# A language-model layer on eight cores: first quarters of the attention weights ahead of the gather, variance by a Gram matrix, and new orders on four engines

**Profiler page.** One profiled execution on the slowest core, in us unless ns is written; L12 is line 12 of the kernel. 1 busy time (PEld: TensorE's weight loads), 2 busy tenths in 40 slices (PEclk: granted clock), 3 DMA queues, 4 the chain that ended last, 5 costly groups with the idle time before them and its releaser, 6 DMA issues.

```text
span 130.1 us, 2070 instructions; the slowest of 8 cores (128.1 to 130.1 us)
## 1 busy us (share of the span) xinstructions
PE 109.0 (84%) x641; PEld 68.6 (53%) x641; DVE 75.3 (58%) x167; ACT 72.5 (56%) x217; POOL 82.8 (64%) x88
## 2 busy tenths in 40 slices
PE   0059999999889865999779996789999999799990
PEld 0047657463444322544444444454689888678860
DVE  2041254826679896677987997731553366694302
ACT  0130134693869919769678984822095578765400
POOL 2510030249679997756999999977999999305000
PEclk9999999999999998559999999999999999999999
DMA  3354999999999999999999506560601700000202
GB/s 25 84 134 131 226 272 331 341 295 320 280 302 307 292 328 317 320 315 292 248 307 353 203 27 158 131 200 0 161 0 26 215 5 0 0 0 3 81 0 81
DMA packets 14486, 23.13 MB, mean 178 GB/s; under 512 B 1440, under 2 KB 6560, under 8 KB 14476
## 3 DMA queue, kind: packets, MB, share of 16 engines
q1 hardware_dynamic: 9004, 14.25, 37.1%
q0 software_dynamic: 4704, 8.73, 24.8%
q10 hardware_dynamic: 768, 0.03, 0.3%
HBM read 22.48 MB, written 0.52 MB: 177 GB/s over the span
## 4 chain that ended last, share of the span: by engine, by line
PE 64%; DVE 12%; POOL 7%; ACT 6%; issue 4%; DMA 4%; SPq 1%; ACTq 0%; DVEq 0%; POOLq 0%
PE scores L701 8%; PE bank L741 6%; PE bank L677 5%; ACT probs L404 5%; PE scores L757 4%; PE scores L758 4%; DMA emb_w<-tok_b 4%; PE bank L773 4%; PE bank L774 4%; PE bank L758 3%; PE bank L757 3%; PE scores L657 3%; POOL w_lo L337 3%; PE bank L709 3%; PE scores L677 3%
## 5 line engine op out<-in xcount | busy, mean ns | idle before, releaser
L404 ACT ACTIVATE probs<-scores,neg_max 128x256 f32<-128x256 f32 x64 | 29.5, 481 | 8.7 <-DVE neg_max L512 7.7
L337 POOL TENSOR_TENSOR w_lo<-w,w_hi 128x512 fp32r<-128x512 f32 (+1 forms) x24 | 28.3, 1200 | 0.0
L512 DVE TENSOR_REDUCE neg_max<-scores 128x4 f32<-128x1024 f32 x16 | 19.3, 1219 | 7.7 <-PE scores L701 7.7
L701 PE MATMUL scores<-k_split,q_all 64*128 64x512 f32 x64 | 19.1, 677 | 4.9 <-ACT probs L404 4.6
L523 DVE SCALAR_TENSOR_TENSOR probs<-probs,ratio 128x256 f32<-128x256 f32 x32 | 19.0, 634 | 0.4
L331 POOL TENSOR_TENSOR ratio<-sums,minus_one 128x2 f32<-128x2 f32 x16 | 12.2, 762 | 9.6 <-ACT probs L404 9.4
L404 ACT ACTIVATION_READ_ACCUMULATOR probs<-scores,neg_max 128x1 f32 x64 | 13.7, 214 | 0.0
L409 ACT ACTIVATE d_t<-bank 128x512 f32<-128x512 f32 x16 | 9.6, 602 | 4.7 <-PE bank L709 4.7
L709 PEld LDWEIGHTS bank<-ident,probs 128*128 128x128 f32 x64 | 8.0, 156 | 8.1 <-issue 4.5
L709 PE MATMUL bank<-ident,probs 128*128 128x128 f32 x64 | 11.5, 302 | 0.9 <-ACT d_t L409 0.7
L757 PE MATMUL scores<-w_lo,q_t 128*128 128x512 f32 (+1 forms) x28 | 11.1, 398 | 0.0
(11 more groups left out here) (144 smaller groups left out, 209.8 us busy)
## 6 DMA issues: line engine op xcount, KB each, us to landing
w<-w_t SPq DMA_DIRECT2D x4, 1024.0 KB, 21.4
w_hi<-w_t POOLq DMA_DIRECT2D x4, 1024.0 KB, 18.0
weights<-w_t SPq DMA_DIRECT2D x3, 768.0 KB, 25.6
w<-w_t SPq DMA_DIRECT2D x2, 768.0 KB, 30.4
w_hi<-w_t POOLq DMA_DIRECT2D x2, 768.0 KB, 34.7
w_hi_a<-w_t POOLq DMA_DIRECT2D x2, 768.0 KB, 6.0
weights<-wq_t SPq DMA_DIRECT2D x2, 512.0 KB, 6.7
weights<-wk_t SPq DMA_DIRECT2D x2, 512.0 KB, 6.7
```

The costliest lines, as they stand in the source:

```text
L337: pool.tensor_tensor(low, raw, high.bitcast(F32), ALU.subtract).then_inc(lo_ok, 1)
L404: activation(probs[:, n % SLOTS, a, :], b[0][:, a * T:(a + 1) * T], ACT.Exp, bias=neg_max[:, n, a:a + 1], accum_out=sums[:, n, a:a + 1]).t ...
L512: vec.tensor_reduce(neg_max[:, 2 * n:2 * n + 2, :].rearrange("p u a -> p (u a)"), scores[n % 2][:, :].rearrange("p (a t) -> p a t", a=4), ...
L701: last = matmul(b[s][:, :], q_all[rows, c, y, i * P:(i + 1) * P], k_split[rows, c, :, :].rearrange("p a t -> p (a t)"), start=True, stop=True)
```

**Old kernel.**

| | before |
|---|---|
| timed runs, us | 131.59, 132.93, 134.11 (median 132.93) |
| profiled execution, span of the slowest core, us | 130.1 (cores 128.1 to 130.1) |
| TensorE busy | 109.0 us, 84% |
| VectorE / ScalarE / GpSimd busy | 75.3 / 72.5 / 82.8 us |
| mean granted clock, die 0 / die 1 | 0.973 / 0.974 |
| DMA | 23.13 MB, mean 178 GB/s |
| wk, wq halves, issue to landing | median 6.7 us |

**Task.**

```python
h = (emb[x] @ W + b) * sqrt(512)                 # 75 -> 512
# differential attention on layernorm(h): 16 heads, two 16-wide halves each
p1, p2 = softmax(q1 @ k1.T / 4), softmax(q2 @ k2.T / 4)
attn = p1 @ v - lambda_full * (p2 @ v)
attn = attn * rsqrt(mean(attn ** 2) + 1e-5) * subln_weight * (1 - LAMBDA_INIT)
h = h + attn @ Wo.T
# feed-forward on layernorm(h), 512 -> 2 x 1408 -> 512, inputs of both products rounded to 8-bit steps
x1, x3 = split(quant(x) @ w13.T)
inner = rmsnorm(relu(x1) ** 2 * x3) * norm_w
h = h + quant(inner) @ w2.T
```

**Patch.** The quantities computed are the same. wq and wk are loaded and multiplied in three column pieces (128, 128, 256); the first piece of each is asked for before the gather. The variance of a row is now its quadratic form in the Gram matrix of the centred embedding (GR, YV), summed with epsilon on VectorE; one power serves both tiles; the inverse deviation is spread by TensorE (RV) and multiplied onto the transposed rows on VectorE. The embedding product (EM) moves to the middle of the attention loop. The reciprocal of the sums moves from GpSimd (RS) to VectorE (RT). The first quantisation scale is formed without the deviation, which enters only the inverse scale (LI). The 20 warm-ups after the first transposes go; 32 stand ahead of them, 34 after the last product of the kernel, and the fillers inside the attention loop are gone. Nine rests LO and one LO2, and one transposed copy (DT 8) are moved to VectorE; it also has five of the six norm-weight products, where it had two, and GpSimd has one. GpSimd now issues its casting loads between rests, and waits (GO) for unit 17's mix ahead of the fourth. The job lists of all four engines and the bank of each job are new: the weight products are interleaved with the first scores.

```diff
-WARM_UPS = 20
-HALF = D // 2
+WARM_UPS = 34
+COLS = [(0, P), (P, P), (2 * P, 2 * P)]
+COLS_OF = [COLS, COLS, [(0, D // 2), (D // 2, D // 2)]]
...
+DVE_CENTRES = (1,)
+DVE_SCALES = ((1, 0),)
+BY_ACT = [(i, part) for i in range(TT) for part in range(len(PARTS)) if (i, part) not in DVE_SCALES]
...
+FLOOR = 1e-5 * float(np.sqrt(EPS))
...
+FILL = {('ET', 0): 16}
...
-            load_half(0, wq_t, 0)
+            def load_piece(m, src, piece):
+                c0, w = COLS_OF[m][piece]
+                sp.dma_start(wqkv[:, m, :, c0:c0 + w], src.rearrange("(k p) e -> p k e", p=P)[:, :, c0:c0 + w]).then_inc(w_in[m][piece], 16)
+
+            load_piece(1, wk_t, 0)
+            load_piece(0, wq_t, 0)
             for i in range(TT):
                 sp.wait_ge(gathered[i], 16)
-            load_half(1, wk_t, 0)
-            load_half(0, wq_t, 1)
-            load_half(1, wk_t, 1)
-            for half in range(2):
-                load_half(2, wv_t, half)
...
-                    rsqrt(rstd[:, n:n + 1], var_eps[:, n:n + 1], 1, var_ok, n + 1, rstd_ok)
+                    rsqrt(rstd[:, :], var_eps[:, :], TT, var_ok, 1, rstd_ok)
+                elif kind == "GO":
+                    pool.wait_ge(mixed_ok, n)
...
-                elif kind == "QE" and n >= 2:
-                    pool.wait_ge(masks_ok, 3)
-                    pool.wait_ge(k_all_ok, n - 1)
-                    for a in range(2):
-                        pool.tensor_scalar(k_split[:, n, a, :], k_all[:, :], half_mask[:, a:a + 1], None, ALU.mult).then_inc(k_split_ok, 1)
-                elif kind == "RS":
-                    pool.wait_ge(exp_ok, 4 * (n + 1))
-                    us = slice(2 * n, 2 * n + 2)
-                    pool.tensor_tensor(ratio[:, us], sums[:, us, 1], minus_one[:, :], ALU.pow).then_inc(rs_ok, 1)
...
+                elif kind == "GR":
+                    act.wait_ge(gram_done, 1)
+                    activation(gram[:, :], b[0][0:E1, 0:E1], ACT.Copy).then_inc(gram_ok, 1)
...
+                    act.wait_ge(inv_ok, i + 1)
...
-                    dve.wait_ge(emb_done, n + 1)
-                    step(vec.bn_stats(stats[:, n, :], bank[FIXED_BANKS["EM", n]][:, :]))
-                    step(vec.bn_aggr(mv[:, n, :], stats[:, n, :]))
-                    vec.tensor_scalar(var_eps[:, n:n + 1], mv[:, n, 1:2], float(D), EPS, ALU.mult, ALU.add).then_inc(var_ok, 1)
+                    dve.wait_ge(quad_done, 1)
+                    dve.wait_ge(floor_ok, 1)
+                    step(vec.tensor_tensor(squares[:, :, 0:E1], b[0][:, 0:TT * E1].rearrange("p (i e) -> p i e", i=TT), vecs[:, :, :], ALU.mult))
+                    vec.tensor_reduce(var_eps[:, :], squares[:, :, :], AX.X, ALU.add).then_inc(var_ok, 1)
                 elif kind == "VS":
-                    for i in range(TT):
-                        dve.wait_ge(rstd_ok, i + 1)
-                        vec.tensor_scalar(vs[:, i, :], vecs[:, i, :], rstd[:, i:i + 1], None, ALU.mult).then_inc(vs_ok, 1)
+                    dve.wait_ge(rstd_spread, 1)
+                    vec.tensor_tensor(vs_t[:, :, :].rearrange("p i t -> p (i t)"), b[0][0:E1, 0:T], vec_t[:, :, :].rearrange("p i t -> p (i t)"),
+                                      ALU.mult).then_inc(vs_t_ok, 1)
...
-                    if n < 2:
-                        for a in range(2):
-                            vec.tensor_scalar(k_split[:, n, a, :], b[1][:, 0:T], half_mask[:, a:a + 1], None, ALU.mult).then_inc(k_split_ok, 1)
-                    else:
-                        need(dve, k_split_ok, 2 * n if n > 2 else 0)
-                        vec.tensor_copy(k_all[:, :], b[1][:, 0:T]).then_inc(k_all_ok, 1)
+                    for a in range(2):
+                        vec.tensor_scalar(k_split[:, n, a, :], b[1][:, 0:T], half_mask[:, a:a + 1], None, ALU.mult).then_inc(k_split_ok, 1)
...
-                    dve.wait_ge(rs_ok, n + 1)
+                    dve.wait_ge(exp_ok, 4 * (n + 1))
                     us = slice(2 * n, 2 * n + 2)
+                    step(vec.reciprocal(ratio[:, us], sums[:, us, 1]))
...
+                elif kind == "M0":
+                    i, c0, chunks = NORMS[n]
+                    heads, us = slice(c0 * HC, (c0 + chunks) * HC), slice(i * H + c0 * HC, i * H + (c0 + chunks) * HC)
+                    dve.wait_ge(exp_ok, 2 * us.stop)
+                    vec.scalar_tensor_tensor(out=ms[:, i, heads], in0=sums[:, us, 0], scalar=EPS, in1=sums[:, us, 0],
...
+                elif kind == "DT":
+                    dve.wait_ge(d_turned, n + 1)
+                    need(dve, av_done, n // 2 - 1)
+                    vec.tensor_copy(d_t[:, n % 4, :, :, :], b[0][:, :].rearrange("p (u j t) -> p u j t", u=2, j=TT)).then_inc(d_t_dve_ok, 1)
...
-                    vec.tensor_scalar(c_(n, MINUS), mv[:, n, 0:1], -1.0, None, ALU.mult).then_inc(mean_ok, 1)
+                    if n in DVE_CENTRES:
+                        vec.tensor_scalar(xn[:, n, :], h[:, n, :], mv[:, n, 0:1], None, ALU.subtract).then_inc(centred_ok, 1)
+                    else:
+                        vec.tensor_scalar(c_(n, MINUS), mv[:, n, 0:1], -1.0, None, ALU.mult).then_inc(mean_ok, 1)
                     vec.tensor_scalar(c_(n, VAR), mv[:, n, 1:2], EPS, None, ALU.add).then_inc(var2_ok, 1)
                 elif kind == "L2":
+
                     dve.wait_ge(centred_ok, n + 1)
                     step(vec.tensor_reduce(c_(n, AMAX), xn[:, n, :], AX.X, ALU.max, apply_absolute_value=True))
+                    vec.tensor_scalar(c_(n, AMAX), c_(n, AMAX), FLOOR, 1.0 / 127.0, ALU.max, ALU.mult).then_inc(amax_ok, 1)
+                    dve.wait_ge(amax_ok, n + 1)
+                    vec.reciprocal(c_(n, SCALE), c_(n, AMAX)).then_inc(scale_ok, 1)
+                elif kind == "LI":
+                    dve.wait_ge(amax_ok, n + 1)
                     dve.wait_ge(rstd2_ok, n + 1)
-                    step(vec.tensor_scalar(c_(n, AMAX), c_(n, AMAX), c_(n, RSTD), 1e-5, ALU.mult, ALU.max))
-                    step(vec.reciprocal(c_(n, SCALE), c_(n, AMAX)))
-                    vec.tensor_scalar(c_(n, SCALE), c_(n, SCALE), 127.0, c_(n, RSTD), ALU.mult, ALU.mult).then_inc(scale_ok, 1)
-                    vec.tensor_scalar(c_(n, INV), c_(n, AMAX), 1.0 / 127.0, None, ALU.mult)
+                    vec.tensor_scalar(c_(n, INV), c_(n, AMAX), c_(n, RSTD), None, ALU.mult).then_inc(inv_ok, 1)
                 elif kind == "L3":
+                    if n in DVE_CENTRES:
+                        dve.wait_ge(scale_ok, n + 1)
+                        vec.tensor_scalar(xn[:, n, :], xn[:, n, :], c_(n, SCALE), ROUND, ALU.mult, ALU.add).then_inc(rounded_ok, 1)
                     dve.wait_ge(rounded_ok, n + 1)
                     vec.tensor_scalar(xn[:, n, :], xn[:, n, :], ROUND + 127.0, ROUND - 128.0, ALU.min, ALU.max).then_inc(biased_ok, 1)
                 elif kind == "G2":
...
+                elif kind == "I0":
+                    dve.wait_ge(sums_ok, NC * n + NC - 1)
+                    step(vec.tensor_reduce(ms_part[:, n:n + 1], sum_sq[:, n, 0:NC - 1], AX.X, ALU.add))
+                    vec.tensor_scalar(ms_part[:, n:n + 1], ms_part[:, n:n + 1], F * EPS, None, ALU.add).then_inc(ms_part2_ok, 1)
                 elif kind == "I1":
                     dve.wait_ge(sums_ok, NC * (n + 1))
-                    step(vec.tensor_reduce(c_(n, MS), sum_sq[:, n, :], AX.X, ALU.add))
-                    vec.tensor_scalar(c_(n, MS), c_(n, MS), 1.0 / F, EPS, ALU.mult, ALU.add).then_inc(ms2_ok, 1)
-                    step(vec.tensor_reduce(c_(n, AMAX2), amax_3[:, n, :], AX.X, ALU.max))
+                    dve.wait_ge(ms_part2_ok, n + 1)
+                    vec.tensor_scalar(c_(n, MS), sum_sq[:, n, NC - 1:NC], ms_part[:, n:n + 1], 1.0 / F, ALU.add, ALU.mult).then_inc(ms2_ok, 1)
+                elif kind == "IA":
+                    dve.wait_ge(amax2_ok, NC * (n + 1))
+                    vec.tensor_reduce(c_(n, AMAX2), amax_3[:, n, :], AX.X, ALU.max).then_inc(amax_all_ok, 1)
                 elif kind == "IB":
                     dve.wait_ge(rms2_ok, n + 1)
...
-                    dve.wait_ge(scaled2_ok, len(PARTS) * n[0] + n[1] + 1)
+                    if n in DVE_SCALES:
+                        dve.wait_ge(scale2_ok, i + 1)
+                        step(vec.tensor_scalar(part, part, c_(i, SCALE2), ROUND, ALU.mult, ALU.add))
+                    else:
+                        dve.wait_ge(scaled2_ok, BY_ACT.index(n) + 1)
...
-                    matmul(b[0][:, :], wq_high[:, 0:P], wq_high, start=True, stop=True)
+                    for _ in range(2):
+                        matmul(b[0][:, 0:2 * P], ident_high, ident[:, :].bitcast(BF16), start=True, stop=True)
...
+                elif kind == "GR":
+                    pe.wait_ge(emb_ct_ok, 1)
+                    for k in range(KD):
+                        last = matmul(b[0][0:E1, 0:E1], emb_ct[:, k, :], emb_ct[:, k, :], start=(k == 0), stop=(k == KD - 1))
+                    last.then_inc(gram_done, 1)
```

(152 more changed lines are left out.)

36 lines of the change are left out of this document (12 added, 24 removed), and 12 rows, old and new, of tables (FIXED_BANKS, mixed).

**Outcome.** The edit cost 4.2% of the run time.

The changed kernel took 137.88 us (137.11 to 140.07) against 133.52 us before: slower, ratio 1.042 with a 95% interval of 1.033 to 1.051. The ratios and intervals here compare only executions in the faster of the chip's two states, while the medians are of all executions, which is why 1.042 is not the quotient of the medians. The profiled execution took 137.78 us; its slowest core spans 136.0 us, against 130.1.

A forecast was written before the change was run, and what follows sets the result against it. The front until the first scores and the attention loop, whose engines wait on each other, were taken to set the end. 132.9 - 6.5 (front) - 4 (attention) - 1 (feed-forward) + 0.5 (end) = 121.9; predicted 122 us, range 117 to 127.5.

The forecast's parts named there:

- The front: Start to first scores: earlier warm-ups, one power and a shorter path start scores at about 15.5 us; gain 6.5 us (5 to 8).
- The attention loop: Attention loop: interleaving the weight products and moving the reciprocal to VectorE removes stalls, for a gain of 4 us.
- the strongest way to the other side: Attention loop: clock at half without fillers, rests waiting on VectorE and late weights take back 11 us, giving 134 us.
- The clock: Attention loop without fillers: a dip stays, no gain counted; in the opposing case the clock falls to half for most of it.
- Feed-forward: Feed-forward, where TensorE is nearly full: the shorter scale chains give a gain of 1 us.
- The end: After the last product: 34 warm-ups, 3.8 us, against the last sum and store; a loss of about 0.5 us.

**Why the prediction was wrong.**

The forecast was 122 us, range 117 to 127.5; the kernel took 137.88 us, and 133.52 before.

- **Main cause: cast loads issued behind rests on GpSimd.** The first feed-forward weights, w13, come in six column pieces, and each piece's rests need its cast load. The new job list issues the casts of pieces 1 and 2 at 42.2 us, after two rests of piece 0, where the old list did so at 28.4. The rests of piece 1 then wait 12.3 us for them, and the power of the first attention norm, whose input was ready at 48.6 us, starts at 59.9 behind them. TensorE stands idle for 10.8 us on the slowest core, 2.8 to 9.8 on the others. With only the casts put back early (and the wait ahead of the fourth dropped) the kernel took 130.73 us instead of 137.88; with only the casts moved late in the old kernel it took 146.74 instead of 134.2. With the casts left late but all five powers moved ahead of rests it took 133.79, so the order behind the rests carries more than half of what the late casts cost.
- **The front: right in mechanism, its size in part luck.** The forecast gave 6.5 us (5 to 8) and scores at 15.5 us; they start at 16.4 instead of 22.4, a gain of 6.1. But the slowest cores of five later variations with the same front start them at 17.4 to 18.6 us, which is 3.8 to 5.0 us of gain, and by the medians of the eight cores the changed kernel gained 4.5. The forecast took the 32 early warm-ups to delay the transposes by 0.5 us; they began at 7.16 us, 0.4 after their input was ready at 6.72.
- **The attention loop: the step that failed.** It was credited with 4 us, for interleaved weight products and for ratios freed from GpSimd. From first scores to the transposes of tile 0's feed-forward input it took 71.0 us instead of 62.7, 8.3 us more. The removed stalls were read off the old chain, and the new order of GpSimd's own list was not walked through: where each cast is issued, which rest waits for it, what stands behind. The new list had all of it. The credit was also too large by itself: with the casts early the same stretch took 61.2 us, 1.5 less than before and not 4 (2.2 less by the medians of the eight cores). The prediction did name "weights that GpSimd now asks for late" as the strongest way to the other side, but as an addition to a clock that would fall, and priced it at 134 us, which is within 2% of before; the slowdown by over 2% that came had a chance of 0.03.
- **The clock: not the cause.** The granted clock was 0.50 from 53.7 to 61.6 us, while TensorE stood, and 0.73 from 62 to 72, so slow products came after the standstill (four score products 2.08 us, against 1.13 at full clock). The old kernel had such a stretch too: TensorE busy for 7.68 us from 52 to 60 at 0.62, here 8.36 us from 60 to 70 at 0.63. With only the first two attention powers moved ahead of rests, and still no fillers, the clock was 1.00 from 52 to 70 us, yet the kernel took 138.32 us, as TensorE stood still for 9.4 us later. Without fillers but with early casts the mean clock of the profiled cores was 0.95 to 0.97 and the kernel took 130.73 us, less than before with fillers. The fillers were never put back, so what they are worth is open.
- **Feed-forward: a gain of 1 us was forecast; it lost 3.** From the input of tile 0 to that of tile 1 it took 18.0 us instead of 14.5; the rest gained 0.5. The scaling of tile 1, now on VectorE, took 4.94 us beside GpSimd's rests and 0.49 us when GpSimd had to wait until VectorE had rounded tile 1. The prediction counted which engine does an operation, not what runs beside it. That wait gave 1.7 us alone (136.22 us), since two norm-weight products then collided with the rests (5.05 us, not 1.29) and TensorE waited 2.7 us for VectorE; with early casts as well the kernel took 126.99 us, and its feed-forward 41.1 us from the input of tile 0 to the last product, against 41.7 in the old kernel and 44.6 in the changed one.
- **The end: right in kind.** 34 warm-ups after the last product run 3.73 us, to 135.7; the span ends 4.0 us after the last product, 3.3 before: 0.8 us lost where 0.5 was forecast. No run took them away alone.

**What to carry to other kernels.**

When a change gives an engine a new in-order list, walk that list with the landing times of its loads: a load that is issued from the list stands behind everything ahead of it, and a small job behind a consumer of that load inherits the whole wait. Put issues early and the small jobs that others wait for ahead of bulk work; do it for all of them, as moving two of five powers gained nothing (138.32 against 137.88 us) and moving all five gave 133.79. A gain read from the old chain says only what is removed, so look as hard for what the new order will wait for.
